# First norm with chunk pairs added before the products with ones, six content row buffers, and new ready-list weights

### What is the reference?

```python
xn = layernorm(x)
# s: latent attention, 16 heads, causal
kv_c = rmsnorm(xn @ W_kv) * g_kv            # rank 256
q_c  = xn @ W_q                             # rank 512
k = concat(heads(kv_c @ W_kdec, 64), rope(heads(xn @ W_krope, 32)))
q = concat(heads(q_c @ W_qdec, 64), rope(heads(q_c @ W_qrope, 32)))
v = heads(kv_c @ W_vdec, 64)
s = concat(softmax(causal(q @ k.T / sqrt(96))) @ v) @ W_o
# g: two layers of windowed attention (window 512, 8 heads of 64) and a gated MLP
y = xn
for l in range(2):
    q, k, v = split(shift_token(y) @ wqkv[l])
    q, k = rotary_xpos(l2norm(q) * qs, l2norm(k) * ks)
    y = y + local_attention(q, k, v) @ wo[l]
    h = layernorm(shift_token(y)) * lg + lb
    a, gate = split(h @ w1[l] + b1)         # 2730 each
    y = y + (a * gelu(gate)) @ w2[l] + b2
return x + s * silu(y)
```

### What was edited?

- The two 128x512 chunks of a pair are added first: GpSimd adds two chunks of x into a new buffer `xsb` (operation `xs`), VectorE adds the two squared chunks in place (`sqS`). One product with ones then serves a pair, so that 16 `lsx` and 16 `lsq` operations hold one product each where they held two.
- `xsb` lies where the weights `wkdec` and `wvdec` go; these are loaded by a new operation `wl`, after the last `lsx`. The loads of `wq`, `wkrope` and `wqrope` are issued between GpSimd's adds.
- The content rows go through six buffers `cst` in place of three.
- Durations and weights of the lists of the first stage (`fops`, `furgent`) and of both attention stages (`ops`, `urgent`) are set anew, so every engine's order changes there. Waits on `kn_v` and `ld_v` are added ahead of two VectorE operations.

```diff
     cst = region(R1_AT, 12288, [(f"cst{j}", [128, 2048], BF16) for j in range(3)])
+    cst += region(R2_AT + 28672, 12288, [(f"cst{j}", [128, 2048], BF16) for j in range(3, 6)])
...
     (vst,) = region(R3_AT, 8192, [("vst", [128, 4096], BF16)])
+    xsb = region(R3_AT + 8192, 8192, [(f"xsb{j}", [128, 512], F32) for j in range(4)])
...
-            fops["lsx", b, i] = ("PE", 2.0, [("x", b, i)] + free_pair)
-            fops["lsq", b, i] = ("PE", 2.0, [("sqA", b, i)] + free_pair)
+            fops["xs", b, i] = ("POOL", 1.5, [("x", b, i)] + ([("lsx", b - 1, i)] if b else []))
+            fops["lsx", b, i] = ("PE", 0.53, [("xs", b, i)] + free_pair)
+            fops["sqS", b, i] = ("DVE", 0.85, [("sqA", b, i)])
+            fops["lsq", b, i] = ("PE", 0.53, [("sqS", b, i)] + free_pair)
...
+    fops["wl", 0] = ("POOL", 1.1, [("lsx", 3, 3)])
...
-        old = [("cD", row - 3)] + [("ctQ",) + conts[k] for k in (i - 12,)] if row > 2 else rope_end
+        old = rope_end
+        if row > 5:
+            old = [("cD", row - 6), ("ctQ",) + conts[i - 24]]
+        elif row > 3:
+            old = rope_end + [(k, 3, 1, j) for k in ("rpD", "rpQ") for j in range(4)]
...
+                              else [("kvn", 3), ("rpA", 3, 1, 3), ("wl", 0)])
         fops[("ctE",) + ev] = ("DVE" if b % 2 else "ACT", 0.7 if b % 2 else 0.6, [("ct",) + ev] + old)
         fops[("ctQ",) + ev] = ("DVE" if b % 2 else "POOL", 0.6 if b % 2 else 1.1,
...
-    for u, kinds in ((0, ("rpS", "cD", "kvV", "kvsA",)),
-                     (0.7, ("rpEe", "qc",)),
-                     (1, ("kvn", "ctEe", "vEe",)),
-                     (1.4, ("lnV",)),
+    for u, kinds in ((0, ("wl", "cD", "kvsA",)),
+                     (0.1, ("ctEe",)),
+                     (0.5, ("ctQe",)),
+                     (0.6, ("lnV",)),
+                     (0.7, ("rpEe", "v",)),
+                     (1, ("kvn",)),
+                     (1.7, ("vEe",)),
...
                      (5.3, ("ctEo",)),
-                     (5.5, ("sqA", "lsq",)),
-                     (5.9, ("rpEo",)),
+                     (5.5, ("sqA", "rpEo",)),
+                     (5.8, ("nbV",)),
+                     (5.9, ("qc",)),
+                     (6, ("lapS",)),
                      (6.3, ("rp",)),
-                     (7.4, ("ctQe",)),
-                     (7.5, ("lsx",)),
-                     (8.6, ("lnA",)),
-                     (8.8, ("nbm",)),
+                     (7.9, ("rpS",)),
+                     (8.7, ("nbm",)),
                      (9, ("ct",))):
         for k in kinds:
             furgent[k] = u
...
-                ops["qk", b, t, c] = ("PE", 1.72, [])
+                ops["qk", b, t, c] = ("PE", 1.95, [])
                 ops["qkA", b, t, c] = ("ACT", 0.6, [("qk", b, t, c)] + ([("rope2", b - 1, t)] if b else []))
-                ops["sq", b, t, c] = ("POOL", 1.08, [("qkA", b, t, c)])
+                ops["sq", b, t, c] = ("POOL", 1.5, [("qkA", b, t, c)])
                 ops["bc", b, t, c] = ("PE", 0.22, [("nrmA", b, t), ("rope2", b, t)])
                 ops["bcV", b, t, c] = ("DVE", 0.7, [("bc", b, t, c)])
-            ops["nrm", b, t] = ("PE", 0.87, [("sq", b, t, 3)])
+            ops["nrm", b, t] = ("PE", 0.5, [("sq", b, t, 3)])
             ops["nrmV", b, t] = ("DVE", 0.7, [("nrm", b, t)])
             ops["nrmA", b, t] = ("ACT", 1.35, [("nrmV", b, t)] + ([("bc", b - 1, t, 3)] if b else []))
             ops["rot", b, t] = ("SP", 3.0, [("qkA", b, t, 3)] + prev)
-            ops["rope1", b, t] = ("DVE", 2.45, [("nrm", b, t), ("tbl", b)])
+            ops["rope1", b, t] = ("DVE", 3.8, [("nrm", b, t), ("tbl", b)])
             ops["ropeP", b, t] = ("POOL", 4.4, [("rot", b, t), ("tbl", b)])
-            ops["rope2", b, t] = ("DVE", 2.45, [("rope1", b, t), ("ropeP", b, t)])
+            ops["rope2", b, t] = ("DVE", 2.8, [("rope1", b, t), ("ropeP", b, t)])
...
-            ops["wo", b, m] = ("PE", 0.87, [("nmV", 4 * b + 3)])
+            ops["wo", b, m] = ("PE", 1.0, [("nmV", 4 * b + 3)])
             ops["woV", b, m] = ("DVE", 0.7, [("wo", b, m)])
...
-        ops["sc", n] = ("PE", 0.00084 * (cols + 128 * item_mask(n)[2]), new_w + ([("ex", n - 2)] if n > 1 else []))
-        ops["ex", n] = ("ACT", 1.08, [("sc", n)] + ([("av", n - 3)] if n > 2 else []))
+        ops["sc", n] = ("PE", 0.00055 * cols + 0.2 + 0.08 * item_mask(n)[2], new_w + ([("ex", n - 2)] if n > 1 else []))
+        ops["ex", n] = ("ACT", 1.11, [("sc", n)] + ([("av", n - 3)] if n > 2 else []))
         new_p = ([("nmV", 4 * w + p - 1)] if n else []) + [("vV", w, 3)] if j == 0 else []
-        ops["av", n] = ("PE", 0.00084 * cols, [("ex", n)] + new_p)
+        ops["av", n] = ("PE", 0.00105 * cols + 0.05, [("ex", n)] + new_p)
...
-    for u, kinds in ((0, ("nmV", "sq", "tbl", "rot", "lst", "lsA", "lsV", "vV")), (0.5, ("nmA",)),
-                     (1, ("sc", "nrmV", "lq", "lqd")), (1.5, ("lap",)),
-                     (2, ("ex", "bc", "bcV", "ropeP", "qkA")), (3, ("nrm", "nrmA", "rope1")), (4, ("av", "woV")),
-                     (5, ("rope2", "lqP", "lax")), (7.5, ("lapP",))):
+    for u, kinds in ((0, ("nmV", "sq", "tbl", "rot", "lsA", "lsV", "vV",)),
+                     (0.5, ("nmA",)),
+                     (1, ("sc", "nrmV", "lqd",)),
+                     (1.5, ("lap",)),
+                     (1.6, ("nrmA",)),
+                     (2, ("lq", "bcV", "qkA",)),
+                     (2.05, ("bc",)),
+                     (2.1, ("ex", "woV",)),
+                     (2.4, ("ropeP",)),
+                     (3, ("nrm", "rope1",)),
+                     (4, ("av",)),
+                     (4.05, ("lapP",)),
+                     (4.4, ("lst",)),
+                     (5.3, ("lqP",)),
+                     (6.7, ("lax",)),
+                     (7.2, ("rope2",))):
         for k in kinds:
             urgent[k] = u
-    for i, (k, b) in enumerate((("v", 0), ("qk", 2), ("qk", 0), ("v", 2), ("qk", 1), ("v", 1), ("wo", 0),
-                                ("qk", 3), ("v", 3), ("wo", 1), ("wo", 2), ("wo", 3))):
-        urgent[k, b] = 3.1 + 0.4 * i if i < 2 else 6 + 0.1 * i
+    for k, b, u in (("v", 0, 3.1), ("qk", 2, 3.5), ("qk", 0, 6.2), ("v", 2, 5.4), ("qk", 1, 3.15), ("v", 1, 6.5), ("wo", 0, 0.6), ("qk", 3, 6.7), ("v", 3, 6.8), ("wo", 1, 6.9), ("wo", 2, 7), ("wo", 3, 7.1)):
...
-        for j in range(3):
-            e.wait_ge(S(f"cd{j}"), (96, 80, 80)[j])
+        for j in range(6):
+            e.wait_ge(S(f"cd{j}"), 48 if j < 4 else 32)
...
                     else:
                         e.wait_ge(S("n0_v"), 3 * b)
                 if kind == "lsx":
-                    e.wait_ge(S(f"xb{b}" if b else f"xa{i}"), 16)
+                    e.wait_ge(S("xs_g"), 4 * b + i + 1)
+                    src = xsb[i][:, :]
                 else:
-                    e.wait_ge(S("n0_a"), 4 * b + i + 1)
-                for q in range(2):
-                    c = 2 * i + q
-                    o = c * (T + 1) + 1 + b * 512
-                    so = (i % 2) * 1024 + q * 512
-                    src = y[:, o:o + 512] if kind == "lsx" else sqr0[:, so:so + 512]
-                    mm = e.matmul(bank(0 if kind == "lsx" else 1), onesf[:, :], src,
-                                  start=(c == 0), stop=(c == 7))
+                    e.wait_ge(S("sp_v"), 4 * b + i + 1)
+                    src = sqr0[:, (i % 2) * 1024:(i % 2) * 1024 + 512]
+                mm = e.matmul(bank(0 if kind == "lsx" else 1), onesf[:, :], src, start=(i == 0), stop=(i == 3))
                 mm.then_inc(S("n0x_pe" if kind == "lsx" else "n0s_pe"), 1)
             elif kind == "kv":
...
                 e.wait_ge(S("n0_v"), 3 * b + 2)
                 e.scalar_tensor_tensor(out=rstd0[:, :], in0=bank(1), scalar=1.0 / D, in1=rstd0[:, :],
                                        op0=ALU.mult, op1=ALU.subtract).then_inc(S("n0_v"), 1)
+            elif kind == "sqS":
+                b, i = ev[1:]
+                o = (i % 2) * 1024
+                e.wait_ge(S("n0_a"), 4 * b + i + 1)
+                e.tensor_tensor(out=sqr0[:, o:o + 512], in0=sqr0[:, o:o + 512], in1=sqr0[:, o + 512:o + 1024],
+                                op=ALU.add).then_inc(S("sp_v"), 1)
             elif kind == "lapS":
                 b, i = ev[1:]
                 yp = vap(y, 2 * i * (T + 1) + 1 + b * 512, [(T + 1, 2), (1, 512)])
...
             elif kind == "kvn":
                 b = ev[1]
...
+                elif row >= 4:
+
+                    e.wait_ge(S("rq_a"), 32)
+                    for q in range(4):
+                        e.wait_ge(S(f"rd{q}"), 128)
+                e.tensor_copy(out=cst[row % 6][:, b * 512:(b + 1) * 512], in_=pf).then_inc(S("ce_v"), 1)
             elif kind == "ctQo":
                 ty, m, b = ev[1:]
                 G, j = cont_g(*ev[1:])
-                src = cst[(8 * ty + m) % 3][:, b * 512:(b + 1) * 512]
+                src = cst[(8 * ty + m) % 6][:, b * 512:(b + 1) * 512]
```

(98 more changed lines are left out.)

1 line of the change is left out of this document (removed).

### Where does the old version spend its time?

One profiled execution on the slowest core, in us unless ns is written; L12 is line 12 of the kernel. 1 busy time (PEld: TensorE's weight loads), 2 busy tenths in 40 slices (PEclk: granted clock), 3 DMA queues, 4 the chain that ended last, 5 costly groups with the idle time before them and its releaser, 6 DMA issues.

```text
span 2071.6 us, 28732 instructions; the slowest of 8 cores (2058.9 to 2071.6 us)
## 1 busy us (share of the span) xinstructions
PE 1916.4 (93%) x8950; PEld 820.2 (40%) x8950; DVE 816.5 (39%) x1053; ACT 1048.8 (51%) x1372; POOL 542.8 (26%) x410
## 2 busy tenths in 40 slices
PE   5998797898899999999999799889999999999996
PEld 2443232343344444444444233334444444444443
DVE  2576646647653222222211764765222222222222
ACT  2667313577652388711341456855247751147780
POOL 0337337425552000000002733636100000000015
PEclk8999998899999999999999889999999999999998
DMA  8314732102036334344345210213733534464428
GB/s 214 91 31 93 203 103 51 41 11 52 11 62 122 60 71 99 63 82 72 60 80 110 51 31 18 45 21 55 128 58 77 105 74 81 72 154 90 81 81 261
DMA packets 98302, 169.10 MB, mean 82 GB/s; under 512 B 41840, under 2 KB 59376, under 8 KB 96624
## 3 DMA queue, kind: packets, MB, share of 16 engines
q0 software_dynamic: 19584, 84.94, 23.5%
q1 hardware_dynamic: 77280, 81.81, 14.4%
q10 hardware_dynamic: 1296, 0.52, 0.1%
HBM read 214.43 MB, written 29.36 MB: 118 GB/s over the span
## 4 chain that ended last, share of the span: by engine, by line
PE 73%; DVE 6%; issue 5%; DMA 5%; ACT 5%; POOL 3%; SPq 0%; ACTq 0%; DVEq 0%; POOLq 0%
PE P L982 24%; PE P L1007 13%; PE P L1024 6%; PE P L1041 5%; PE P L867 4%; PE P L875 3%; PE P L946 3%; PE P L898 3%; PE P L746 2%; DMA x_ld<-xT 2%; PE P L917 2%; PE P L927 2%; PE P L808 1%; ACT pm L1558 1%; PE P L771 1%
## 5 line engine op out<-in xcount | busy, mean ns | idle before, releaser
L982 PE MATMUL P<-XB,w1r 128*128 128x512 bf16 (+1 forms) x2752 | 597.6, 378 | 4.5 <-DVE mid L1314 4.0
L982 PEld LDWEIGHTS P<-XB,w1r 128*128 128x128 bf16 (+1 forms) x2752 | 268.2, 98 | 333.3 <-issue 9.9
L1558 ACT ACTIVATE pm<-P,bnd 128x1024 bf16<-128x1024 f32 (+1 forms) x320 | 305.6, 986 | 96.6 <-PE P L1024 92.9
L1007 PE MATMUL P<-mid,w2r 128*128 128x512 bf16 (+1 forms) x1408 | 352.9, 379 | 0.0
L1541 ACT ACTIVATE glu<-P,pcol 128x512 bf16<-128x512 f32 (+1 forms) x176 | 120.3, 687 | 369.2 <-PE P L982 368.4
L1314 DVE SCALAR_TENSOR_TENSOR mid<-P,pcol,glu 128x512 bf16<-128x512 f32 (+1 forms) x176 | 131.6, 749 | 402.5 <-ACT glu L1541 402.5
L1007 PEld LDWEIGHTS P<-mid,w2r 128*128 128x128 bf16 (+1 forms) x1408 | 132.9, 97 | 172.3 <-issue 30.2
L1481 ACT ACTIVATE PB<-P,bnd 128x1024 bf16<-128x1024 f32 x144 | 152.4, 1089 | 62.3 <-PE P L946 33.8
L1024 PE MATMUL P<-qh,kh 96*128 96x512 bf16 (+3 forms) x640 | 170.7, 347 | 6.6 <-ACT pm L1558 6.0
L1041 PE MATMUL P<-pm,vh 128*128 128x512 bf16 (+3 forms) x640 | 169.7, 346 | 4.1 <-DVE pm L1334 4.1
L1690 POOL DMA_DIRECT2D w1r<-w1h x80 | 43.0, 538 | 438.7 <-PE P L982 430.8
(11 more groups left out here) (157 smaller groups left out, 2269.8 us busy)
## 6 DMA issues: line engine op xcount, KB each, us to landing
w1r<-w1h POOLq DMA_DIRECT2D x88, 512.0 KB, 6.2
w2r<-w2h POOLq DMA_DIRECT2D x32, 704.0 KB, 6.8
x_ld<-xT SPq DMA_DIRECT2D x32, 256.0 KB, 5.4
out<-o_st SPq DMA_DIRECT2D x32, 256.0 KB, 4.7
y<-xT SPq DMA_DIRECT2D x3, 2048.0 KB, 17.0
QW<-wqkvh POOLq DMA_DIRECT2D x6, 1024.0 KB, 13.3
v_scratch<-vst SPq DMA_DIRECT2D x4, 1024.0 KB, 4.6
kc_scratch<-cst SPq DMA_DIRECT2D x8, 512.0 KB, 4.3
```

Source lines behind the costliest of these rows:

```text
L982: mm = e.matmul(bank(2 * (i % 3) + q)[0:mw, :], wb[:, k * 256 + q * 128:k * 256 + q * 128 + mw], xbc(k, tb * 512, 512), start=(k == 0), st ...
L1007: mm = e.matmul(bank(6 + j % 2), W2R[ch % 2][0:kp, k * 128:k * 128 + 128], mid[0:kp, k * 1024 + blk * 512:k * 1024 + blk * 512 + 512], sta ...
L1558: e.activation(out=pm[i % 3][:, lo:hi], in_=P1[:, (i % 2) * 1024 + lo:(i % 2) * 1024 + hi], func=AF.Exp, bias=bnd[:, 20:21], scale=MLA_SCA ...
```

### How long did it take before?

| | |
|---|---|
| time, median of 3 runs | 2079.1 us (2075.04 lowest) |
| the profiled execution's own time | 2073.54 us |
| its span, slowest of the cores | 2071.6 us (2058.9 to 2071.6) |
| TensorE busy (matmul) | 1916.4 us, 93% |
| ScalarE, VectorE, GpSimd busy | 1048.8, 816.5, 542.8 us |
| TensorE busy from 260 to 311, 311 to 363, 363 to 415 us | 47.44, 41.30, 45.45 us |
| from 415 to 466, 466 to 518, 518 to 570 us | 48.94, 46.03, 42.44 us |
| from 570 to 1036 us | 457.75 of 466 us |
| from 1140 to 1192, 1192 to 1244, 1244 to 1296 us | 40.46, 48.53, 49.56 us |
| from 1296 to 1347, 1347 to 1400 us | 45.07, 43.43 us |
| mean granted TensorE clock | 0.961 |

### What did the forecast say?

Between 40 and 200 us TensorE was taken to bound the kernel, after that and in windowed attention chains between engines. 2079 - 14 - 7 - 10 = 2048 us; predicted 2047 us, 8 times in 10 between 2015 and 2076.

### Faster or slower?

New time over old: 0.9853, so faster.

The changed kernel took 2046.9 us (median of 4 runs, 2044.05 to 2054.07) where the kernel before took 2079.1 (median of 3): a ratio of 0.9853 with a 95% interval of 0.9829 to 0.9878. Executions in which the cores of one die ran at a lower clock and took some per cent longer, as happens with every kernel here, are left out of all times and ratios. A ratio is estimated from the rest of the runs of both kernels and is not exactly the quotient of the two medians. The profiled execution itself took 2054.07 us, the longest of the four, with cores from 2031.2 to 2052.2 us.

A forecast was written before the change was run, and what follows sets the result against it.

The forecast's parts named there:

- 21 us in the first stage: First stage: 14 us from halving the products with ones and 7 us from six content row buffers.
- The attention lists: Both layers' attention stages: new priorities may recover a fifth of TensorE's idle time, 14 us; 10 us counted.
- the way to a slower kernel: Attention stages: lists made for durations the chip does not keep cost each 20 us of stalls, about 2090 us.
- Half the products with ones: First stage: one float32 product with ones per pair of chunks removes half of them; 14 us kept.
- 18 us of removed work on the path: First stage, chain to 240 us: half of 36 us of products with ones, before allowing for new adds.
- Six row buffers: First stage: six content row buffers shorten the 21.10 us wait on a row's store at 204.90; 7 us counted.

### Why the time was right and its parts were not

**The main cause.** The gain of 32.2 us (2079.1 to 2046.9) has two nearly equal parts. The largest single one is the new lists of the attention stages: put alone into the old kernel, durations and weights together, they took it to 2061.1 us where the kernel before, run beside it, took 2075.3, and made the two stages 16.8 us shorter (means of the cores in the traces). The other is the first stage, 14.9 us shorter in the whole change. The forecast had it the other way round: 21 us in the first stage and 10 in the lists.

**The attention lists: 10 us forecast, 16.8 measured.** The forecast expected them to recover a fifth of TensorE's idle time, 38 and 35 us by its reading (its own rows give 33 for the second layer; the stages themselves idle 35.3 and 34.9 us, mean of the cores), and counted nothing for a faster clock. With the lists alone, idle time gave only 4 of the 16.8 us. The other 13 are busy time at the same number of products: the granted clock rose from 0.91 to 0.93 in layer 1 and from 0.90 to 0.95 in layer 2, where busy time fell from 224.8 to 215.8 us. In the whole change the stages became 11.8 us shorter, and there idle time gave 7.8 of it, while busy time rose in layer 1, where two cores fell to a clock of 0.81 (last section). So the step that failed is the size and half of the mechanism: less idle time came back than the forecast's 14 us, and the clock, which it left out, gave the rest. (In every trace two cores lack some 2% of their product records, which shifts all these means alike.) The clock fits the length of the pauses: in layer 2 pauses of over 2 us fell from 20.6 to 13.0 us of a nearly equal idle time, and the time at 1.2 GHz from 51.6 to 26.0 us. That the shorter pauses raised the clock is read from these traces and was not tried by itself. The Trainium skill, "TensorE: Matmul & The Clock Gate", section "Part 1: The HAM clock gate", says that the clock follows how busy the engine has been; these stages agree.

**The weights need their durations.** The forecast named as the way to a slower kernel that lists made for durations that the chip does not keep would cost stalls, for about 2090 us. With the new weights on the old durations the kernel took 2090.4 us, 1.0078 of before, and TensorE idled 42.8 us in layer 2's attention where it had idled 34.9. The two stages became 9.2 and 5.8 us longer, not 20 each, and at a clock no lower than before. In the change itself weights and durations came together, and that way did not happen. New durations with the old weights were not tried, so what each does is only half known.

**Half the products with ones: 14 us forecast, 9.4 measured.** With the products put back and the adds taken out, the first stage was 9.4 us longer and the kernel 9.4 us slower (2056.3 us). The step that was mis-sized is that 18 us of removed work on the path would come back nearly whole. On one core the products with ones took 61.1 us undone and 34.3 us with the adds, 26.8 less, and all of TensorE's work fell by 22.0 us, but its idle time grew by 10.0. So TensorE's work bounds this stage only in part. The idle time grew at the start: the sums of block 0 now wait 6.5 us for VectorE's adds, its projections then wait for ScalarE's casts, and its first q projection started 4.9 us later than without the adds. Products also ran slower (mean product of the projection to the compressed k/v 518 ns against 458 without the adds, with the clock of the stage at 0.91 against 0.95). Only the later blocks gained.

**Six row buffers: 7 us forecast, none measured.** With three buffers the first stage was 275.9 us against 277.0 and the kernel took 2047.1 us against 2046.9. The forecast took the wait on a row's store for a lack of buffers. In the kernel before it was a store issued at 204.9 us, behind a 3 MB load of the first layer's QKV weights (issued at 199.8 to 200.9), and with more row buffers TensorE met the next store behind the same load: v's, 21.0 us to landing, 11.6 us of wait. With that load issued later, behind v's stores, the longest landing of a store of v on one core fell from 20.2 to 6.3 us, the wait disappeared, the first stage became 14.8 us shorter and the kernel took 2039.0 us. That is a fault in the order of transfers that the change left in place. Whether six buffers are worth anything once the load is moved was not tried. The Trainium skill, "DMA: Bandwidth & Descriptors", section "Issuing engines are not separate DMA queues", says that transfers started by different engines run on the same 16 DMA engines and interleave; the trace agrees, with a load from GpSimd and a store from SyncE.

**The rest of the first stage: not counted, about 5.5 us.** The forecast put the new order of the first stage at nothing. The first stage was 286.4 us with the pair adds undone and 291.9 before, and the difference is left for the new order and the weight loads that moved with it, since the buffers gave nothing. What in them does it stays open: moving block 0's projections ahead of block 1's sums, alone, made that stage 4.7 us longer.

**The sum.** Forecast: 14 + 7 + 10 = 31 us. Measured, by the lengths of the stages: 9.4 for the adds, nothing for the buffers, 5.5 for the rest of the first stage and 16.8 for the attention lists alone, 31.7 together, where the medians fell by 32.2. The total was right by luck: one term was too small by 7 and two were too large by 12, with 5.5 not counted. Each ratio has an interval of up to 0.4% to either side, 8 us, so the two smaller terms rest on the lengths of the stages in one trace each.

### What carries over to other kernels?

When an order is changed, compare busy time and granted clock of the stage, not only idle time: the same products cost 4% less time here at a higher granted clock (215.8 against 224.8 us), at nearly the same idle time. A scheduler's priorities should be moved together with the durations that they were fitted to: moved without them, they cost 0.8% here. Before buying more buffers for a store that lands late, look at what else moves at that moment: where a large load stood in front here, more buffers only handed the wait to the next store, and issuing the load later removed it.

### What did the hardware show that was not expected?

In the profiled execution of the changed kernel two cores, 0 and 1, held a clock of 0.81 for 143 and 150 us of layer 1's attention, with TensorE almost wholly busy, while others had 1.00 in the same stretch of their spans. Core 0, then core 3 (length, TensorE's busy time and products, other engines, then clock):

```profile
400.00:430.00 30.00, 30.00 (x160) 12.74 (x160) 7.68 (x12) 19.20 (x23) 3.12 (x3) 0.81 0.00 1
```

```profile
400.00:430.00 30.00, 29.95 (x192) 13.83 (x192) 7.57 (x9) 24.37 (x32) 10.27 (x7) 1.00 0.08 19
```

Full work did not bring the clock back: 160 products against 192 in 30 us. The two cores took 264.7 and 261.3 us for that stage, the other six 251.1 to 255.6, and they were the slowest cores of that execution. With the weight load issued later, cores 0, 1, 4 and 5 did the same; in the other six profiled executions no core did. This gave back part of what the lists had won in layer 1: 6.1 us alone, 2.7 in the whole change, 5.0 on its six other cores. The Trainium skill, "TensorE: Matmul & The Clock Gate", section "Seeing it yourself", tells of a peak-current limiter that takes a die to 13/16 of the clock, which is 0.81; the level agrees, but here two cores of a die had it and core 3 of the same die did not. Why some executions meet it and others do not was not tried.
